# Causal attention kernel: nine key-by-query tile pairs per head instead of twelve, three picked by data, with interleaved operand rows

### What does this kernel compute?

```python
q, k, v = split(layernorm(x) @ w_attn.T)           # (B, 32, T, 16) each
q, k = rope(q), rope(k)
attn = softmax(where(causal, q @ k.T / 4, -inf))   # (T, T) per head
y = attn @ v
y += gating * softmax(q @ ak.T / sqrt(512)) @ av   # 10 adapter tokens
x = x + layernorm(y @ w_proj.T)
h = layernorm(x)
x = x + layernorm((silu(h @ W_gate.T) * (h @ W_up.T)) @ W_down.T)
```

### Which lines change?

Of a core's near tiles each is seen either by both its query tiles or by the second alone, and for each near tile that the first query tile does not see there is one far tile that the second does. The change puts one of the two in a shared slot: tokens, tables, query tile and a column of ones are chosen by arithmetic with factors 0 and 1 read from the input. Each head then has nine tile pairs. The query operand holds five tiles (two owned, three chosen) in place of two. High, low and extra rows are interleaved by four, so that a head takes 64 rows and two heads the two halves of the partitions, each with matmuls of its own; no zeros are stacked. Rounds have five steps. The first normalisation moves from VectorE to ScalarE, and the addition of the adapter's output from VectorE to GpSimd. The diff is cut to its core.

```diff
-PARTS = 3 * D
-ROWS = PARTS + 4
-KROWS = 2 * ROWS
+QT = TILES + 3
+QC = QT * P
...
+CHOSEN = QT - TILES
+VERSIONS = SLOTS + CHOSEN
+STEPS = [[(OWN[0], 0, TILES)], [(0, 1, 2), (1, 1, 2)], [(OWN[1], 1, 2), (2, 1, 2)], [(NEAR, 2, 3), (NEAR + 1, 3, 4)],
+         [(NEAR + 2, 4, 5)]]
 NST = len(STEPS)
-OWN_STEP = [next(i for i, slots in enumerate(STEPS) if own in slots) for own in OWN]
+OWN_STEP = [next(i for i, blocks in enumerate(STEPS) if own in [slot for slot, _, _ in blocks]) for own in OWN]
+USES = {slot: [(slot, 1)] for slot in range(NEAR)}
+USES[OWN[0]] = [(OWN[0], None)]
+for _j in range(CHOSEN):
+    USES[NEAR + _j] = [(NEAR + _j, 0), (NEAR + CHOSEN + _j, 1)]
+USES[OWN[1]] = [(VERSIONS - 1, 1)]
 LAG = 2
 ITEMS = [("k", 0, 0), ("k", 1, 0), ("k", 0, 1), ("q", 0, 0), ("k", 1, 1), ("q", 1, 0)]
-ITEM_OUT = 16 * 2 * 2
+STORED = [("k", 0, 0), ("k", 1, 0), ("k", 0, 1), ("q", 0, 0), ("c", 0, 0), ("k", 1, 1), ("q", 1, 0), ("c", 1, 0)]
+STORED_AT = [STORED.index(item) for item in ITEMS]
...
 def maxima_of(n):
-    return [("max", n, p, what) for p in range(PAIRS) for what in (0, 1, 2)] if n < NSUB else []
+    return [("max", n, what) for what in ("near0", "near1", "own", "two", "one")] if n < NSUB else []
 
 
 M0, M1 = maxima_of(0), maxima_of(1)
-BESIDE_V = [[], [], [], M0[0:1], M0[1:2], M0[2:3], M0[3:4], M0[4:5], M0[5:6], M1[0:1], [("turn", 0)], M1[1:3], M1[3:4], M1[4:5], M1[5:6], []]
+FIRST_MAX = (1, 1)
+BESIDE_V = [[], [], [], M0[0:1], M0[1:2], M0[2:3], M0[3:4], M0[4:5], M1[0:1], [("turn", 0)], M1[1:2], M1[2:3], M1[3:4], M1[4:5], [], []]
 
 
...
-        k_parts = dram("k_parts", [H, 2, D, T])
-        q_parts = dram("q_parts", [H, 2, D, QW])
+        k_parts = dram("k_parts", [2, H, D, T])
+        q_parts = dram("q_parts", [2, H, D, QC])
+        kept = dram("kept", [2 * D, T + QC])
...
+        q_op = sb.put("q_op", [P, H // 2, QC], F32R)
...
+            def store_parts(k):
+                kind, g, _ = STORED[k]
+                _, n, first = stored(k)
                 to = k_parts if kind == "k" else q_parts
-                n = BLK if kind == "k" else QW
-                for part, src, made in ((0, part_h, high), (1, part_l, low)):
-                    sp.wait_ge(made, i + 1)
-                    for half in range(2):
-                        sp.dma_start(to[g * HT:(g + 1) * HT, part, HALF * half:HALF * (half + 1), b * BLK:b * BLK + n],
-                                     src[:, i % 2, half, 0:n].bitcast(F32)).then_inc(parts_out[i], 16)
-            def load_parts(op, src, both, done):
-                once = 2 * D if both == 0 else 0
-                sp.dma_start(op[both:both + 2 * D].bitcast(F32), src.rearrange("k w p t -> (k w) p t")).then_inc(done, 16)
-                sp.dma_start(op[once:once + D].bitcast(F32), src[0]).then_inc(done, 16)
+                for part, src, ready in ((0, part_h, high), (1, part_l, low)):
+                    sp.wait_ge(ready, k + 1)
+                    sp.dma_start(to[part, g * HT:(g + 1) * HT].rearrange("h (w z) t -> (h w) z t", z=2)[:, :, first:first + n],
+                                 src[:, k % 2, :, 0:n].bitcast(F32)).then_inc(parts_out[k], 16)
+            def load_rows(op, parts, which, done):
+                for r, part in enumerate(which):
+                    sp.dma_start(op[r::4].bitcast(F32), parts[part].rearrange("(p s) d t -> (s d) p t", s=2)).then_inc(done, 16)
 
             def load_q(g):
-                src = q_parts.rearrange("(g p s) k w t -> g s k w p t", g=NQG, s=2)
-                for s in range(2):
-                    load_parts(q_op[s * ROWS:s * ROWS + PARTS, s, g * HT // 2:(g + 1) * HT // 2], src[g, s], D, q_in[g])
+                load_rows(q_op[:, g * HT // 2:(g + 1) * HT // 2], q_parts[:, g * HT:(g + 1) * HT], (0, 0, 1), q_in[g])
 
             def load_k(n):
-                src = k_parts.rearrange("(n p s) k w t -> n s k w p t", p=PAIRS, s=2)
                 if n >= NBUF:
-                    sp.wait_ge(s_ps, NST * PAIRS * (n - NBUF + 1))
-                for s in range(2):
-                    load_parts(k_op[n % NBUF][s * ROWS:s * ROWS + PARTS], src[n, s], 0, k_in[n % NBUF])
+                    sp.wait_ge(s_ps, NST * (n - NBUF + 1))
+                load_rows(k_op[n % NBUF], k_parts[:, SUB * n:SUB * (n + 1)], (0, 1, 0), k_in[n % NBUF])
 
             def extra_rows_k(buf, done):
-                for s in range(2):
-                    sp.dma_start(k_op[buf][s * ROWS + PARTS:(s + 1) * ROWS].bitcast(F32),
-                                 over(extra[:, 0:T].bitcast(F32), PAIRS, 1)).then_inc(done, 16)
+                sp.dma_start(k_op[buf][3::4].bitcast(F32), over(kept[:, 0:T], PAIRS, 1)).then_inc(done, 16)
 
             def place_maxima(n):
                 sp.wait_ge(m_ready, n + 1)
                 for s in range(2):
                     for part in range(2):
-                        to = q_op[s * ROWS + PARTS + part:s * ROWS + PARTS + part + 1, s, PAIRS * n:PAIRS * (n + 1)]
+                        at = HEAD_ROWS * s + 4 * part + 3
+                        to = q_op[at:at + 1, PAIRS * n:PAIRS * (n + 1)]
                         sp.dma_start(to.bitcast(F32).rearrange("r p (i q) -> r (p i) q", q=P),
-                                     row[SUB * s:SUB * (s + 1), n % 2, part]).then_inc(max_in[n % 2], 16)
+                                     row[PAIRS * QT * s:PAIRS * QT * (s + 1), n % 2, part]).then_inc(max_in[n % 2], 16)
 
...
+            def scale_and_shift(t):
+                pool.wait_ge(x_stats, t + 1)
+                pool.tensor_tensor(rstd[:, t:t + 1], veps[:, t:t + 1], minus_half[:, 0:1], op=ALU.pow).then_inc(x_rstd, 1)
+                pool.wait_ge(x_rstd, t + 1)
+                if NEAR <= t < NEAR + CHOSEN:
+                    c = t - NEAR
+                    if c == 0:
+                        pool.wait_ge(picks_ready, 6)
+                    pool.tensor_scalar(rstd[:, t:t + 1], rstd[:, t:t + 1], take1[:, c:c + 1], None, ALU.mult).then_inc(x_scale, 1)
+                    pool.wait_ge(x_scale, c + 1)
...
+            def take_first(g):
+                act.wait_ge(rot, 2 * ITEMS.index(("q", g, 0)) + 2)
+                if g == 0:
+                    act.wait_ge(picks_ready, 6)
+                for j in range(CHOSEN):
+                    act.activation(picked[:, :, j * P:(j + 1) * P], qr[:, g, :, 0:P], ACT.Copy, scale=take0[:, j:j + 1]).then_inc(taken0, 1)
 
...
+            def mix_tokens(c):
+                dve.wait_ge(x_norm, NEAR + c + 1)
+                nc.vector.scalar_tensor_tensor(xs[:, NEAR + c], xs[:, NEAR - 2 - c], take0[:, c:c + 1], xs[:, NEAR + c],
+                                               ALU.mult, ALU.add).then_inc(x_mixed, 1)
+            def mix_tables(c):
+                dve.wait_ge(tables_part, c + 1)
+                far, near = [slice(slot * P, (slot + 1) * P) for slot in (NEAR + c, NEAR - 2 - c)]
+                nc.vector.scalar_tensor_tensor(table[:, :, far], table[:, :, near], take0[:, c:c + 1], table[:, :, far],
+                                               ALU.mult, ALU.add).then_inc(tables_mixed, 1)
 
...
+            def choose(g):
+                for j in range(CHOSEN):
+                    at = slice(j * P, (j + 1) * P)
+                    dve.wait_ge(taken0, CHOSEN * g + j + 1)
+                    nc.vector.scalar_tensor_tensor(picked[:, :, at], qr[:, g, :, P:QW], take1[:, j:j + 1], picked[:, :, at],
+                                                   ALU.mult, ALU.add).then_inc(chosen, 1)
...
+            def join(n, e):
+                b = n % 2
+                dve.wait_ge(ring_read, e + 1)
+                nc.vector.tensor_tensor(cand[:].rearrange("p t h k -> p t k h"), over(raw[:, b], TILES, 1), over(own_or_far, SUB, 3),
+                                        op=ALU.add).then_inc(m_step, 1)
+                dve.wait_ge(m_step, 3 * n + 1)
+                if n >= 2:
+                    dve.wait_ge(ring_ps, INDEX["turn", n - 2] + 1)
+                nc.vector.tensor_reduce(neg[:, b, :, 0:TILES].rearrange("p h t -> p t h"), cand[:], axis=AX.X, op=ALU.min).then_inc(m_step, 1)
+                dve.wait_ge(m_step, 3 * n + 2)
+                nc.vector.tensor_tensor(cand2[:], over(neg[:, b, :, 0:TILES], CHOSEN, 2), over(of_tile, SUB, 1), op=ALU.add).then_inc(m_step, 1)
+                dve.wait_ge(m_step, 3 * n + 3)
+                nc.vector.tensor_reduce(neg[:, b, :, TILES:QT], cand2[:], axis=AX.X, op=ALU.min).then_inc(neg_ready, 1)
...
                 if what == "max":
-                    pair, which = entry[2:]
-                    if pair == which == 0:
-                        pe.wait_ge(k_in[n % NBUF], 64 * (n // NBUF + 1))
+                    which = entry[2]
+                    if which == "near0":
+                        pe.wait_ge(k_in[n % NBUF], 48 * (n // NBUF + 1))
                     keys = k_op[n % NBUF]
-                    for b in range(2):
-                        s, t, half = (b, 0, 0) if which == 2 else (which, 1, b)
```

(168 more changed lines are left out.)

292 lines of the change are left out of this document (167 added, 125 removed).

### Where does the old version spend its time?

How to read it: one execution, slowest core, us unless ns; L and a number is a source line. 1 busy time by engine, 2 the same in 40 slices (tenths; PEclk the granted TensorE clock), 3 DMA queues, 4 the chain that set the end, 5 groups by cost and what they waited for, 6 DMA issues and landing times.

```text
span 258.0 us, 4164 instructions; the slowest of 8 cores (249.9 to 258.0 us)
## 1 busy us (share of the span) xinstructions
PE 228.3 (88%) x1600; PEld 162.7 (63%) x1600; DVE 159.8 (62%) x248; ACT 114.8 (45%) x186; POOL 70.2 (27%) x68
## 2 busy tenths in 40 slices
PE   5589799987199998999999999999996699999990
PEld 2268588755087776465555555545662599999980
DVE  6779997853037952877777877745169455334434
ACT  5143562022001215756867665678636563611121
POOL 7458757330000000010710341001106525500001
PEclk9959999997659999999999999999999799999996
DMA  6995035779997991841605230033059600000002
GB/s 152 324 320 186 0 52 148 203 215 156 161 293 142 152 191 71 322 97 32 123 3 124 68 60 0 4 122 125 1 163 402 291 3 0 3 0 0 4 0 81
DMA packets 13732, 30.92 MB, mean 120 GB/s; under 512 B 2380, under 2 KB 5708, under 8 KB 13584
## 3 DMA queue, kind: packets, MB, share of 16 engines
q1 hardware_dynamic: 13712, 30.65, 45.2%
HBM read 24.42 MB, written 5.77 MB: 117 GB/s over the span
## 4 chain that ended last, share of the span: by engine, by line
PE 62%; DVE 11%; DMA 10%; SPq 7%; issue 4%; ACT 4%; POOL 1%; DVEq 0%; ACTq 0%
PE ps_gu L1151 13%; PE ps_m L995 10%; PE ps_s L1026 9%; PE ps_y L1055 9%; PE ps_t L939 6%; PE ps_d L1160 5%; SPq L324 4%; DMA k_op<-k_parts 3%; DMA k_parts<-part_l 3%; DMA xs<-in_x 2%; PE ps_m L1108 2%; DVE xs L669 2%; PE ps_m L998 2%; DVE yq L874 1%; PE ps_a L963 1%
## 5 line engine op out<-in xcount | busy, mean ns | idle before, releaser
L623 ACT ACTIVATE prob<-ps_s 128x512 f32<-128x512 f32 x96 | 52.1, 596 | 24.0 <-PE ps_s L1026 23.0
L767 DVE TENSOR_REDUCE neg<-ps_m 128x1 f32<-128x1024 f32 x32 | 38.8, 1220 | 25.3 <-PE ps_m L998 25.3
L504 POOL TENSOR_SCALAR_AFFINE_SELECT prob<-prob 128x512 f32<-128x512 f32 x16 | 10.2, 638 | 110.8 <-ACT prob L623 110.8
L995 PE MATMUL ps_m<-k_op,q_op 104*128 104x512 f32 x96 | 34.3, 434 | 6.0 <-DMA k_op<-k_parts 6.0
L1026 PE MATMUL ps_s<-q_op,k_op 104*128 104x256 f32 (+1 forms) x128 | 34.6, 372 | 0.8 <-ACT ya L590 0.8
L1055 PE MATMUL ps_y<-prob,v 128*17 128x128 f32 (+1 forms) x480 | 28.0, 327 | 0.4 <-ACT y_sb L608 0.3
L995 PEld LDWEIGHTS ps_m<-k_op,q_op 104*128 104x128 f32 x96 | 18.0, 196 | 14.0 <-issue 6.9
L764 DVE TENSOR_REDUCE neg<-ps_m 128x2 f32<-128x1024 f32 x16 | 19.5, 1221 | 6.6 <-PE ps_m L998 6.6
L1026 PEld LDWEIGHTS ps_s<-q_op,k_op 104*128 104x128 f32 x128 | 18.4, 191 | 6.3 <-ACT prob L623 3.2
L451 POOL TENSOR_TENSOR w_l<-w_raw,w_h 128x1536 fp32r<-128x1536 f32 x5 | 17.4, 3483 | 13.0 <-ACT w_h L545 13.0
L884 DVE TENSOR_TENSOR hf<-sl,ps_gu 128x256 f32<-128x256 f32 x11 | 4.6, 420 | 21.1 <-PE ps_gu L1151 21.1
(11 more groups left out here) (157 smaller groups left out, 427.9 us busy)
## 6 DMA issues: line engine op xcount, KB each, us to landing
w_raw<-in_w_ffn SPq DMA_DIRECT2D x11, 768.0 KB, 7.7
k_op<-k_parts SPq DMA_DIRECT2D x16, 256.0 KB, 5.2
xs<-in_x SPq DMA_DIRECT2D x8, 256.0 KB, 6.9
wqk_raw<-in_wqk SPq DMA_DIRECT2D x4, 512.0 KB, 11.4
k_parts<-part_h SPq DMA_DIRECT2D x8, 256.0 KB, 5.4
k_parts<-part_l SPq DMA_DIRECT2D x8, 256.0 KB, 4.0
k_op<-k_parts SPq DMA_DIRECT2D x16, 128.0 KB, 5.6
table<-in_tables SPq DMA_DIRECT2D x1, 1024.0 KB, 12.2
```

The lines of the kernel that those rows point to most:

```text
L623: act.activation(prob[:, w % NPROB, pair], ps_s[:, (y - 1) % NS], ACT.Exp, scale=D ** -0.5).then_inc(s_exp, 1)
L767: nc.vector.tensor_reduce(neg[:, n % 2, which, pair, 1:2], ps_m[:, e % 2].rearrange("p b n -> p (b n)"), axis=AX.X, op=ALU.max, negate=Tru ...
L995: last = nc.tensor.matmul(to, q_op[:, s, PAIRS * n + pair, t * P:(t + 1) * P], keys[:, pair, half * BLK:(half + 1) * BLK], start=True, sto ...
```

### What were the times without the change?

| | before |
|---|---|
| time, median of 3 (us) | 261.64 (259.32 to 262.34) |
| span of the profiled execution, slowest core (us) | 258.0 |
| PE busy | 228.3 (88%) |
| DVE busy | 159.8 (62%) |
| ACT busy | 114.8 (45%) |
| POOL busy | 70.2 (27%) |
| transfers | 30.92 MB, mean 120 GB/s |
| first product of the pass of maxima starts at (us) | 70.1 |
| first scores start at (us) | 103.3 |

### What was expected?

Attention rounds were taken as bound by TensorE. From 261.6 us, less 15 for six rounds and 4 for the last two, plus 8 for transfers and 1 for choosing, less 2, came 249.6; predicted 250 us, range 238 to 262.

### Did it help?

New time over old: 1.081, so slower.

The changed kernel takes 287.59 us (280.45 to 295.06) against 261.99 us of the kernel before on the same chips: 1.081 times as long, 95% interval 1.067 to 1.095.

A forecast was written before the change was run, and what follows sets the result against it.

The forecast's parts named there:

- The time to the first scores: Setup before the attention rounds: larger transfers add 8 us, choosing adds 1, fewer store issues and earlier normalisation give 2 back.
- 8 for transfers: Setup: larger query operand, extra rows and stores, 4 MB, 24 us if fully exposed; about 8 left before first scores.
- 1 for choosing: Setup: choosing the shared slots' contents adds 1 us to the chain.
- 2 for fewer issues and an earlier normalisation: Setup: fewer issues of stores and an earlier first normalisation give 2 us back.
- 8.2 us a round: Attention rounds: TensorE's need after the cut; with VectorE at about 8, a round takes 8.7 us, six rounds giving 15.
- The guess behind the 1.9 and 2.4: Attention rounds: row halves overlap in part, so scores take 1.9 us instead of 3.5, maxima 2.4 instead of 3.8.
- The last two rounds: Last two attention rounds, 18.3 us with ScalarE busy for 14.5: a fifth fewer exponentials saves 4 us.
- The four small joining operations of VectorE: Rounds: VectorE trades six 1.22 us reductions for four and a half plus these, needing about 8 us.
- The way to a slower kernel that I named: Rounds gain nothing, transfers delay scores 12 us, last rounds give back 4: about 270 us; slower by over 1%: 0.12.

### Why was the prediction wrong?

I predicted 250 us and faster; 287.6 us were measured, 1.081 times the time before. The main cause of the outcome is that the first scores start 16.6 us later (99.5 to 116.1 us, mean of the cores): larger transfers, and work that stood in order behind waits for them. The other part is that the 10.3 us that nine tile pairs save in the rounds at full clock (81.1 to 70.8 us) were eaten by idle and by stretches at half clock (81.2 us measured). Most of these begin at gaps of 2 to 4 us, in which TensorE waited for the rows of the maxima to land or for VectorE, held up beside a subtraction on GpSimd; why some stretches came without such a gap stays open. With one stored part given room of its own, two waits in the rounds shortened and one transfer of 1 MB moved behind, all other work kept, the span fell from 274.7 to 257.9 us. The median time was then 266.6 us, beside 262.8 of the kernel before on that chip, with ranges that overlap.

Point by point:

- The time to the first scores was to grow by 7 us: 8 for transfers and 1 for choosing, less 2 for fewer issues and an earlier normalisation. It grew by 16.6. This is the step that failed most. The bytes themselves were not far off: with the wait below removed, leaving out the loads of the chosen query tiles brought the first scores 7.2 us forward. What I did not have is the queue behind them. Two more parts through two buffers made ScalarE wait 17.1 us for a store issued behind 3.5 MB of loads, and work that needed none of it stood in line. With the last part in room of its own, the first scores came 5.5 us earlier; a wait of this kind alone, put into the kernel before, moved its first scores and its span by 7.7 us. The other 3.9 us, and with them the 1 for choosing and the 2 given back, no run took apart.
- TensorE was to need 8.2 us a round, and a round to take 8.7 instead of 11.2. At full clock the rounds with maxima took 9.4 us each (six in 56.2 us on a core that stayed at 1.00), against 11.0 before (six in 66.1 us). On that core scores take 2.3 us a round, maxima 2.7, products 3.0 and transposes 0.7, where 1.9, 2.4, 3.4 and 0.5 were forecast: 8.7 us of work, and 0.6 of waits for VectorE, ScalarE and the rows of the maxima. The guess behind the 1.9 and 2.4 was that the two row halves overlap in part. It is right for products of 512 columns (two in 0.34 us, against 0.48 before) and not seen for those of 128 columns, of which eight took 0.59 us, as two of 512 did before (0.58). So the scores went from 3.5 to 2.3 us, where losing a quarter of their columns would alone give 2.6. VectorE was busy for 7.2 us of a round at full clock, not 8.
- The last two rounds, put at 18.3 us, were to lose 4: this was a misread window. It began in the sixth round. From the start of the seventh to the last start of scores it took 15.0 us before and 14.6 on a core at full clock after. So the gain in the rounds at full clock is 10.3 us, not 19.
- The clock was not a term at all. The sum took full clock for granted, since it stood at 1.00 in all rounds before. There TensorE was busy nearly throughout (80.4 of 81.1 us on the slowest core). In the changed kernel it had ten gaps of 2.0 to 3.7 us on the eight cores, and at nine of them the lower level began, for 31 us on the slowest core, where two rounds took 16.1 and 15.1 us instead of 9 to 10. Two more stretches of 10 us came with no gap of that kind.
- The four small joining operations of VectorE were put down as cheap. They are when alone (the first takes 0.24 us), but that one took 2.28 us beside GpSimd's subtraction of 4.54 us, and TensorE waited for it.
- The end of the kernel, from the last scores on, grew by 3.3 us in the mean (74.2 to 77.5). It was left out of the sum. On the slowest cores 2.7 of 3.8 us lie ahead of the transposes that begin the feed-forward (13.8 to 16.5 us behind the last scores), and in that stretch TensorE now waits 0.9 us for the addition that the change moved to GpSimd. No run took it apart further.
- The way to a slower kernel that I named was that products of 128 columns cost as much as those of 256 and do not overlap, while transfers delay the scores by 12 us. The transfers did delay them. The first half was wrong in its cost: 128 columns took 74 ns each (eight in 0.59 us), 256 columns 91 to 108 (four in 0.36 to 0.43 us). Whether those of 128 overlap is not shown. Idle and the lower clock, which undid the gain in the rounds, were in neither way.

The Trainium skill, in "TensorE: Matmul & The Clock Gate", section "HAM oscillation — how this bites in real kernels", says that idle between bursts of matmuls lets the array fall back to its lower rate, so that the next burst starts cold. The traces agree as to the fall: a gap of 3.2 us put into the kernel before was followed by 0.50 on all eight cores. They add that the return took 3 to 7 us in that kernel's rounds, and mostly 10 to 24 us in the changed one's.

### What carries over to other kernels?

When a change adds items to a ring of buffers that are emptied by stores, look at what is queued ahead of the store that frees the last one, and at what stands behind the waiting instruction on its engine: work that needs nothing of it pays too. When a change takes work off the engine that was busy throughout, do not carry its full clock over; look for every place where it will now stand idle, and count what may follow at half clock. Take a term's stretch from the starts of the instructions that bound it, not from a round window.

### What did the hardware show that I had not expected?

- How long the lower clock lasts differed between the kernels. After 3.2 us of idle the kernel before was back at 1.00 in 3 to 7 us. In the changed kernel with the last stored part in room of its own, shorter waits and the projection weights' transfer moved behind, TensorE was fully busy for 15 us at 0.50 after 2.2 us of idle (129 to 144 us on one core). Which property of the work makes the difference no run separates.
- Nor is a gap a sure sign. Over the changed kernel and its variants a stretch at 0.50 began at 19 of 23 gaps of 2.0 to 3.7 us in the rounds. One core of the changed kernel had the gap of some 2.3 us at 141 us as the others did and stayed at 1.00. Five stretches came without such a gap, one of them on a core with no more idle ahead of it (0.45 us) than others that stayed at 1.00.
- A tiny VectorE operation of 0.24 us took 2.28 us beside one GpSimd subtraction; with that subtraction cut into four pieces TensorE's gap there was 0.86 and 0.87 us instead of 2.25 on two cores.
- Two products of 64 rows and 512 columns on different row halves took 0.34 us at 1.00, less than the 0.48 us of two with 104 rows in the kernel before. Eight of 64 rows and 128 columns took 0.59 us, no less than the same number of columns in two products before.
